# A fused two-layer feed-forward kernel: w1 chunks issued ahead of the w2 and projection products

### Which function is being tuned?

```python
# layer 0
xm = x * styles[:, None, :]
y = clip(einsum('blc,oc->blo', xm, weight) * dcoefs[:, None, :] + bias, -256, 256)
h = bit_linear(y, w1)            # activations rounded to 8 bits per token, weights to -1, 0, 1
h = depthwise_conv1d(h, conv_w, conv_b)        # 1024 channels, 3 taps along the sequence
h = silu(h)
x = x + bit_linear(h, w2)        # scale = 127 / max|h| of the token, again rounded
# layer 1
z = einsum('bsd,bde->bse', x, weight_of(cond)) + bias_of(cond)      # rank 30
h = gelu(z @ ternary(W_fc).T)
x = x + layernorm(h, ln_w, ln_b) @ ternary(W_proj).T
```

### Which lines change?

PE issues the eight w1 chunks in one row, broken only by the two halves of the modulated product, after chunks 3 and 5 (before: 3 and 4). The two halves of the w2 product, which stood behind chunks 5 and 6 with two projection calls ahead of each, follow chunk 7. The first fill is 4 calls in place of 2 + 2 + 3, and the last takes the rest. ACT does the centre taps of chunks 0 and 1 ahead of the last cast (before: of chunk 0), and its second copy of the demodulation stands ahead of the SiLU of chunk 1 (before: behind it). ACT's copy of the hidden scale to `scale_b` is gone: DVE reads the scale from `gbank[0]`, and PE waits for the quantisation before it writes that bank again.

```diff
@@ -125,7 +125,6 @@
         hid = sb("hid", [P, GT, HC])
         h_stat = sb("h_stat", [P, 5, TT])
         h_back = sb("h_back", [P, TT])
-        scale_b = sb("scale_b", [P, GT])
         hq_int = sb("hq_int", [P, GT, HC], INT8)
         hq = sb("hq", [P, HC, GT], BF16)
         x1 = sb("x1", [P, TT, C])
@@ -218,7 +217,6 @@
         max_t_psum = sem("max_t_psum")
         h_scale = sem("h_scale")
         scale_psum = sem("scale_psum")
-        scale_ready = sem("scale_ready")
         hq_rounded = sem("hq_rounded")
         hq_ready = sem("hq_ready")
         w2_psum = sem("w2_psum")
@@ -575,13 +573,6 @@
                         .unsqueeze(2).broadcast_to([SEQ, TT, P // KP, KP]),
                         ACT.Copy).then_inc(z_taken, 1)
 
-            def take_scale(g):
-
-                n = num(g)
-                act.wait_ge(scale_psum, n + 1)
-                wait_past(act, hq_rounded, TT * n)
-                nc.scalar.activation(scale_b[:, :], gbank[0][:, :], ACT.Copy).then_inc(scale_ready, 1)
-
             def cast_hidden(g, t):
 
                 n = num(g)
@@ -612,7 +603,7 @@
                 if setup == 0:
                     round_weight(1, "w2")
                 if b is not None:
-                    for c in range(1, 4):
+                    for c in range(2, 4):
                         centre_tap(num(b), c)
                     load_table(ACT.Silu)
                 if setup == 0:
@@ -620,10 +611,10 @@
                 if a is not None:
                     take_demod(a, 0)
                 for c in range(4, HC):
+                    if c == 5 and a is not None:
+                        take_demod(a, 1)
                     if b is not None:
                         silu(num(b), c - 4)
-                    if c == 5 and a is not None:
-                        take_demod(a, 1)
                     if b is not None:
                         centre_tap(num(b), c)
                     if e is not None and b is None and d is not None:
@@ -651,15 +642,16 @@
                         if b is None:
                             square_chunk(d, c)
                 if b is not None:
-                    take_scale(b)
                     for t in range(TT):
                         if d is not None:
                             square_chunk(d, t)
                         if t == TT - 1 and a is not None:
                             centre_tap(num(a), 0)
+                            centre_tap(num(a), 1)
                         cast_hidden(b, t)
                 elif a is not None:
                     centre_tap(num(a), 0)
+                    centre_tap(num(a), 1)
 
             weight_sum(0, "w1")
             schedule(act, step)
@@ -886,12 +878,12 @@
             def hidden_quantise(g, tiles):
 
                 n = num(g)
-                dve.wait_ge(scale_ready, n + 1)
+                dve.wait_ge(scale_psum, n + 1)
                 wait_past(dve, hq_ready, TT * n)
                 for t in tiles:
                     at = slice(t * P, (t + 1) * P)
                     nc.vector.tensor_tensor(hq_int[:, at, :], hid[:, at, :],
-                                            scale_b[:, at].unsqueeze(2).broadcast_to([P, P, HC]), ALU.mult)\
+                                            gbank[0][:, at].unsqueeze(2).broadcast_to([P, P, HC]), ALU.mult)\
                       .then_inc(hq_rounded, 1)
 
             def residual(g, u):
@@ -1153,7 +1145,7 @@
                 pe.wait_ge(sel_ready, n + 1)
                 if u == 0:
                     wait_past(pe, xq_lo_ready, 2 * n)
-                    wait_past(pe, scale_ready, n - 1)
+                    wait_past(pe, hq_rounded, TT * (n - 1))
                 else:
                     pe.wait_ge(demod_ready, 2 * n + 1)
                 for h in range(2):
@@ -1248,7 +1240,7 @@
                 if not isinstance(n, int) or n + 2 < GROUPS:
                     pe.wait_ge(y_scaled if u else demod_ready, 2 * (n + 2) + 2)
                 elif u == 0:
-                    pe.wait_ge(scale_ready, n + 1)
+                    pe.wait_ge(hq_rounded, TT * (n + 1))
                 elif n + 1 < GROUPS:
                     pe.wait_ge(xq_lo_ready, 2 * (n + 1) + 2)
                 else:
@@ -1356,17 +1348,16 @@
                         decoder_unit(c - 4)
                     if setup == -1 and c == 2:
                         first_modulated()
-                    if c in (3, 4) and a is not None and setup != -1:
-                        modulated(a, c - 3)
-                    if setup == 1 and c == 4:
+                    if c in (3, 5) and a is not None and setup != -1:
+                        modulated(a, c // 2 - 1)
+                    if setup == 1 and c == 5:
                         combined_weight()
-                    if c in (5, 6) and b is not None:
-                        fill(2)
-                    if c in (5, 6) and d is not None:
-                        second(d, c - 5)
                     if setup == 1 and c == 1:
                         decoder_last()
-                fill(3 if b is not None else 5)
+                if d is not None:
+                    second(d, 0)
+                    second(d, 1)
+                fill(4 if b is not None else 5)
                 if d is not None:
                     transpose_x1(d)
                 if setup == 0:
@@ -1387,7 +1378,7 @@
                     proj_sums()
                 if d is not None:
                     fc(d, range(4), b is not None)
-                fill(5 if a is not None else 0)
+                fill(5 if a is not None else 4)
                 if d is not None:
                     for c in range(4, HC):
                         fc(d, [c], b is not None)
```

### What does the profiler show before the change?

The page is one execution under the profiler, slowest core; times in us unless marked ns, Lnnn a source line. Parts: engine busy times, 40 slices in busy tenths (PEclk is TensorE's granted clock), DMA queues, the critical chain, the costliest instruction groups (busy, mean ns, idle before and its releaser), DMA issues. The chain is left out here.

```text
span 434.7 us, 6282 instructions
## 1 busy us (share of the span) xinstructions
PE 363.2 (84%) x1914; PEld 299.4 (69%) x1914; DVE 313.5 (72%) x611; ACT 284.2 (65%) x416; POOL 164.8 (38%) x181
## 2 busy tenths in 40 slices
PE   2728988987669889988998899889888988888996
PEld 1527887756457777777777777777777767577785
DVE  1584888859765888778877887788778867465442
ACT  1268692946596858785878587858885887554710
POOL 2022940071029413951395139513931294031111
PEclk9978998995688999999999999999999989998999
DMA  7980019100000000200020002000100010010011
GB/s 256 440 327 2 2 44 338 53 2 0 1 2 2 0 2 13 86 1 2 14 83 0 0 3 93 0 0 3 47 1 2 9 40 2 0 50 0 0 50 48
DMA packets 13415, 21.91 MB, mean 50 GB/s; under 512 B 1744, under 2 KB 10576, under 8 KB 12752
## 3 DMA queue, kind: packets, MB, share of 16 engines
q1 hardware_dynamic: 12816, 21.42, 13.8%
q10 hardware_dynamic: 576, 0.20, 0.3%
HBM read 17.42 MB, written 4.19 MB: 50 GB/s over the span
## 5 line engine op out<-in xcount | busy, mean ns | idle before, releaser
L1329 PE MATMUL pbank<-wst,gelu 128*128 128x258 f32 x512 | 129.1, 389 | 1.6 <-DVE xs L955 1.6
L1329 PEld LDWEIGHTS pbank<-wst,gelu 128*128 128x128 f32 x512 | 93.4, 192 | 13.8 <-issue 1.2
L408 POOL TENSOR_TENSOR rstd<-ln_stat,minus_half 128x1 f32<-128x1 f32 x32 | 23.1, 723 | 151.8 <-DVE ln_stat L946 151.8
L846 DVE SCALAR_TENSOR_TENSOR cv<-hbank,convw_s,cv 128x504 f32<-128x504 f32 x64 | 47.2, 739 | 42.7 <-ACT cv L516 42.1
L516 ACT ACTIVATE cv<-hbank,convb_s,convw_s 128x512 f32<-128x512 f32 x64 | 48.1, 776 | 39.7 <-PE hbank L1213 39.0
L523 ACT ACTIVATE hid<-cv 128x512 f32<-128x512 f32 x64 | 70.0, 1147 | 0.0
L1213 PE MATMUL hbank<-xq_hi,w1q 128*128 128x512 f32 x128 | 45.9, 441 | 6.9 <-DVE cv L854 5.2
L854 DVE SCALAR_TENSOR_TENSOR cv<-hbank,convw_s,cv 128x504 f32<-128x504 f32 x64 | 46.9, 733 | 0.0
L429 POOL TENSOR_TENSOR square_sum<-square_sum,square 128x512 f32<-128x512 f32 x36 | 46.1, 1280 | 1.8
L1213 PE MATMUL hbank<-xq_lo,w1q 128*128 128x512 f32 x128 | 41.8, 409 | 0.0
L593 ACT ACTIVATE hq<-hq_int 128x1024 bf16<-128x1024 int8 x32 | 36.2, 1130 | 7.2 <-DVE hq_int L893 7.2
(11 more groups left out here) (149 smaller groups left out, 608.3 us busy)
## 6 DMA issues: line engine op xcount, KB each, us to landing
xt_in<-in_x_t SPq DMA_DIRECT2D x8, 512.0 KB, 7.8
xs<-in_x SPq DMA_DIRECT2D x8, 512.0 KB, 8.0
xs<-in_dec_w SPq DMA_DIRECT2D x1, 3840.0 KB, 18.0
out<-xs SPq DMA_DIRECT2D x7, 512.0 KB, 3.0
hid<-in_w_t SPq DMA_DIRECT2D x2, 1024.0 KB, 10.3
gelu<-in_fc_t SPq DMA_DIRECT2D x1, 1024.0 KB, 11.3
gelu<-in_proj_t SPq DMA_DIRECT2D x1, 1024.0 KB, 19.2
modw_s<-in_mod_w SPq DMA_DIRECT2D x1, 256.0 KB, 3.1
```

The costliest lines, as they stand in the source:

```text
L846: nc.vector.scalar_tensor_tensor(out=o[:, :, 1:SEQ], in0=h[:, :, 0:SEQ - 1], scalar=convw_s[:, c, 0:1], in1=o[:, :, 1:SEQ], op0=ALU.mult, ...
L1329: nc.tensor.matmul(pj[:, 0:C + 2], gelu[:, p, c, t * P:(t + 1) * P], wst[:, c, :], start=(c == 0), stop=(c == HC - 1))
```

### How fast was the old version?

| | us |
|---|---|
| time, median of 3 runs | 435.22 (434.67 to 435.63) |
| profiled execution, its own time | 436.64 |
| its span | 434.7 |
| PE matmul busy | 363.2 (84%) |
| DVE busy | 313.5 (72%) |
| ACT busy | 284.2 (65%) |
| POOL busy | 164.8 (38%) |
| mean granted clock of TensorE | 0.947 |
| one loop step (L1162, from 216.69 to 260.21) | 43.5 |

### What was expected?

PE was taken to set the loop's pace at 43.5 us a step. Gaining 2.6 us less 0.3 to 0.6, so 2.0 to 2.3 in 6 to 7 steps, mean 14 us, gave 421.5 us, range 416 to 428.

### Faster or slower?

Run time went down by 3.6%.

The changed kernel takes 420.62 us (median of 4 runs, 417.48 to 420.99); the kernel before, beside it, 435.43 us. The ratio is 0.9641, 95% interval 0.9588 to 0.9693. The profiled execution has a span of 418.7 us and a mean granted clock of 0.941.

The account below looks back on a forecast made before the run.

Parts of the forecast that it names:

- The main cause: Loop: last w1 chunks, 3.5 us apart behind fills and w2 halves, starve ACT and DVE; second residual some 4 us earlier.
- 2.0 to 2.3: Loop: net gain in us forecast for each of 6 to 7 steps, 12 to 16 us in all.
- 2.6 us at the x1 transposes: Loop, PE ahead of the x1 transposes: gain per step from the earlier residual, with some 0.5 us of idle left.
- 1.3 because three projection calls come later: Loop: PE reaches the x1 transposes 3 projection calls sooner, 0.44 us each, 1.3 us, made up later.
- 0.3 to 0.6 us back behind the transposes: Loop: x1 and z copies follow ACT's SiLUs and DVE's maximum, which gain less; 0.3 to 0.6 us taken back.
- The 0.70 and 0.37 us of wait inside the modulated product: Loop, second half of the modulated product: PE's 0.7 + 0.4 us of idle should nearly go.
- the 15.8 us of waits: PE's waits between 120 and 400 us, 10.6 and 3.6 + 1.6 us: what the new order can give back.
- The chunk between the halves: Modulated product: one more w1 chunk, about 0.93 us, between its halves covers 0.7 + 0.4 us of PE idle.
- The moved tap only swaps two ACT operations: ACT's moved centre tap: claimed to change only the order of two ACT operations; no gain or loss given.
- The PSUM read: Scale copy, inside ACT's 9.5 us of waits: dropping it brings little by itself, as quantisation waited for DVE's own tile.
- The way to the slower side: Late w2 halves block DVE at the first residual; maximum and scale slip some 3 us a step, near 440 us; slower 0.03.

### Why was the prediction right, and where two of its steps failed?

The prediction was 421.5 us, the time 420.62 us. **The main cause** of the gain is the one it named: with the w2 products and the projection calls behind the last w1 chunk, ACT and DVE hardly starve for chunks 5 to 7 any more (DVE's waits ahead of their first taps fell from 4.24 to 1.03 us a step). That part alone, without the rest of the change, brought the kernel to 416.45 us from 435.4, at least as much as the whole change did. PE's wait ahead of the x1 transposes fell from 1.77 to 0.48 us a step, as forecast (0.5).

But that the sum came so close is luck: two errors took each other back.

**The loop gained 3.1 us a step, not 2.0 to 2.3.** Steps 3 to 5 went from 43.66 to 40.53 us. The forecast took 2.6 us at the x1 transposes, 1.3 of them from a shorter wait and 1.3 because three projection calls come later, and gave 0.3 to 0.6 us back behind the transposes. Only the shorter wait came as reasoned (1.3 us). The step that failed is the rest of this sum:
- Nothing was given back: PE's wait for z stayed at 1.01 us (1.02 before), and the low-rank product still waits for nothing.
- Calls that are made up later are no gain in themselves, as PE has the same work; they gain where they fill a wait, and the forecast named none at the step's end.
- The 0.70 and 0.37 us of wait inside the modulated product went, as it said, but its 2.0 to 2.3 us left them out. The 0.26 to 0.35 us ahead of the last projection tile went too, and it had not counted them.

The waits that went come to about 2.7 of the 3.1 us; the rest was not traced. From step 2 to the end the kernel gained 20.1 us, more than the 15.8 us of waits that the forecast took for all there was to gain; step 2 alone, with a wait of 3.18 us for the convolution that it did not name, gave 5.1.

What the calls do is seen with the w2 products moved and the calls left in place: the kernel took 425.56 us, and 42.07 us a step; with the calls moved too, 416.45 us and 40.65. As the timelines show it, the calls keep PE at work after the hidden scale is out, while DVE quantises and ACT casts. With the calls in place DVE began its last pair of quantised tiles 1.13 us ahead of PE's next w1 chunk 0 (206.24 against 207.37 us), with them moved 1.96 us (204.26 against 206.22). ACT's copy of the demodulation then came 2.75 us after the first half of the modulated product in place of 3.38. That took away the 0.70 us of wait inside the product, which the prediction meant to fill with a w1 chunk, and the 0.26 to 0.35 us ahead of the last projection tile. That this place in the step, and not only the gaps between the chunks that the calls left, makes the 1.4 us is read from these rows; no run shows it alone.

**The chunk between the halves was worth nothing beside that.** It does what was said when it is alone: 0.9 us a step, 432.82 us. On top of the w2 products and calls only 0.1 us a step was left to gain from it and the ACT changes together (40.65 against 40.53 us): both moves take away the same wait. Outside the loop the rest of the change did matter, both ways: step 2 took 43.2 us in the changed kernel and 46.3 with the w2 products and calls alone, step 0 49.1 and 44.0 us.

**Step 0 was not looked at, and lost 6.5 us.** This is the step with decoder units, set-up products of 16 matmuls each, between the last chunks. Two moves cost there:
- The second half of the modulated product got a second decoder unit in front of it. With it put back in step 0 alone, the kernel took 416.65 us in place of 420.62, and step 0 45.0 in place of 49.1 us.
- "The moved tap only swaps two ACT operations" failed. Ahead of step 0 it moved in front of ACT's rounding of w2, and has to wait for w1 chunk 1. DVE, in order, waited 6.4 us for the rounded weights in place of 4.3, and PE 1.95 us for the convolution. With the tap put back as well the kernel took 414.89 us, and step 0 42.1 us.

Each by itself, on the kernel before, the two made step 0 2.4 us (the half) and 5.0 us (the tap, with the PSUM read) longer.

The tap is perhaps no mere loss: with the PSUM read, and without the rest, it shortened step 2 by 2.7 us, where PE's wait for the convolution fell from 3.18 to 0.82 us, and the kernel with both took 434.68 us in place of 435.85. So this claim came out right in the sum, by luck: the loss in step 0 and the gain in step 2 nearly met.

**The PSUM read** brought nothing in the loop, as said: 43.61 us a step with it and the tap, 43.66 without. It costs nothing either, 1213 ns a tile from PSUM and 1221 ns from SBUF. The Trainium skill, "VectorE: DVE Perf Modes", section "The perf-mode tier table", puts a float32 `tensor_tensor` at the same rate from both memories; the trace agrees.

**The way to the slower side** was that DVE blocks at the first residual. Its mechanism exists: with the w2 products moved and the projection calls left ahead of them, DVE waited 1.37 us there. In the loop of the changed kernel, with the calls behind them, it waits for nothing there.

From step 6 on, the changed kernel takes 2.3 us longer than the one with the w2 products and calls alone (125.1 against 122.8 us). All of it lies behind the last low-rank product: up to there the changed kernel is 0.7 us ahead (85.53 against 86.25 us), and from there on it takes 39.6 in place of 36.5 us, at a granted clock of 0.57 over the first 5 us against 1.00. Open is which part of the change brings the lower clock, or whether it is in every run: each kernel has one profile.

### What carries over to other kernels?

When engines work in order, put the matmuls that feed other engines first, and those that nothing waits for where the others have a chain of their own to finish: taking the calls from between the chunks, three of them to the step's end, was worth 1.4 us a step, nearly as much as the 1.6 us of the w2 products. Don't book postponed work as a gain before you have found the wait that it fills. Two moves that take away the same wait don't add (0.9 and 3.0 us a step alone, 3.1 together), so run the parts alone. And go through each unrolled step of the pipeline: two moves that cost nothing in the loop cost 6.5 us in the one step that has other work in the same places.

### What did the runs show of the hardware?

The granted clock made the loss in step 0 larger than the waits. The windows of 41 to 46 us, before and after (busy us and instructions of PE, PEld, DVE, ACT, POOL, then granted clock, DMA share, GB/s):

```profile
41.00:46.00 5.00, 3.85 (x28) 3.31 (x27) 4.04 (x7) 4.89 (x7) 4.82 (x3) 1.00 0.02 5
```

```profile
41.00:46.00 5.00, 4.98 (x21) 4.21 (x21) 4.55 (x11) 3.85 (x5) 4.33 (x3) 0.57 0.02 5
```

Between the first half of the modulated product and these windows PE stood 1.95 us in the changed kernel, and the granted clock, at 1.00 from 36 to 41 us, fell to 0.57, near the lower of its two levels (1.2 of 2.4 GHz). A decoder unit then took 3.65 in place of 1.98 us. The clock of 40 to 50 us was 0.66 in the kernel with the half put back, 0.56 in the one with tap and PSUM read alone, both with 1.98 to 1.99 us of standing there; it was 1.00 in the kernel before and in the four that have the tap in its old place in step 0. Which of the two, the waits or the lower clock, costs how much in step 0 was not taken apart. The Trainium skill, "TensorE: Matmul & The Clock Gate", section "What's actually happening", says that "the default state is throttled, and activity releases the throttle"; the trace agrees in that the clock, with PE busy for all of 46 to 51 us, was back at 0.94 from 51 to 56 us.

The length of a stand alone does not settle what it costs. In the loop of the kernel before, 1.77 us in each step left the clock at 1.00 from 170 to 290 us. And near the end PE stood 1.79 us ahead of the last low-rank product both in the changed kernel and in the one with the w2 products and calls alone:

```profile
379.11 3.20 PE L1274 MATMUL gbank<-u_all,x_t 128*128 128x64 f32 x16 [1.79 <-ACT x_t L554]
```

```profile
377.58 2.00 PE L1282 MATMUL gbank<-u_all,x_t 128*128 128x64 f32 x16 [1.79 <-ACT x_t L556]
```

In the first the clock of the next 5 us was 0.57, and the product took 3.20 us; in the second it was 1.00, and 2.00 us.
